# A four-layer conditioned block on one core: a new order of TensorE's step, key weights on GpSimd, the second batch's parameters by TensorE

**Trace summary.** How to read it: one execution, slowest core, us unless ns; L and a number is a source line. 1 busy time by engine, 2 the same in 40 slices (tenths; PEclk the granted TensorE clock), 3 DMA queues, 4 the chain that set the end, 5 groups by cost and what they waited for, 6 DMA issues and landing times.

```text
span 404.6 us, 14909 instructions
## 1 busy us (share of the span) xinstructions
PE 370.2 (92%) x5706; PEld 281.0 (69%) x5706; DVE 319.0 (79%) x447; ACT 279.9 (69%) x593; POOL 191.6 (47%) x232
## 2 busy tenths in 40 slices
PE   4958989999999999999999998999999999998875
PEld 3526626787878778687877787878777687776652
DVE  1565677989889888989888989889899988986611
ACT  2523544887787878778786887877777778776651
POOL 5533533554546453555555555545444554532221
PEclk9968999999999999999999999999999999999998
DMA  7583552355565655555554654545555555333321
GB/s 245 205 322 109 154 162 73 87 159 160 165 178 164 184 165 177 167 171 178 165 175 144 189 151 153 169 150 165 178 163 168 169 166 182 93 109 111 94 79 52
DMA packets 38216, 63.19 MB, mean 156 GB/s; under 512 B 8332, under 2 KB 17130, under 8 KB 37898
## 3 DMA queue, kind: packets, MB, share of 16 engines
q1 hardware_dynamic: 24474, 28.01, 25.6%
q10 hardware_dynamic: 13680, 34.30, 24.7%
HBM read 28.61 MB, written 8.50 MB: 92 GB/s over the span
## 4 chain that ended last, share of the span: by engine, by line
PE 61%; issue 12%; DMA 10%; POOL 8%; DVE 4%; ACT 3%; ACTq 1%; POOLq 0%; SPq 0%; DVEq 0%
PE ps_k L380 11%; PE ps_k L436 10%; DMA bc<-rows_dram 8%; PE ps L368 8%; PE ps_g L394 5%; PE ps_g L416 5%; PE ps_f L352 5%; PE ps_h L336 4%; PE ps_g L402 4%; PE ps_h L331 3%; POOL su L705 3%; PE ps_g L426 2%; POOL wu L731 2%; PE ps_g L357 2%; POOL wd L722 1%
## 5 line engine op out<-in xcount | busy, mean ns | idle before, releaser
L722 POOL TENSOR_TENSOR wd<-dpj,bc 128x128 f32<-128x128 f32 x32 | 14.6, 458 | 117.4 <-DMA bc<-rows_dram 110.2
L855 DVE SCALAR_TENSOR_TENSOR wk<-w3s,pa,bc 128x256 f32<-128x256 f32 x64 | 64.8, 1051 | 2.4 <-DMA bc<-rows_dram 2.4
L436 PE MATMUL ps_k<-su,wo 128*128 128x256 f32 x256 | 64.0, 392 | 1.2 <-ACT su L610 1.2
L380 PE MATMUL ps_k<-wk,x 128*128 128x256 f32 x256 | 62.6, 389 | 0.0
L368 PE MATMUL ps<-x,w 128*128 128x256 f32 x256 | 61.1, 382 | 1.0 <-DVE x L863 0.9
L699 POOL TENSOR_TENSOR x<-x,yc 128x512 f32<-128x512 f32 x32 | 40.8, 1274 | 38.3 <-DVE yc L869 38.3
L436 PEld LDWEIGHTS ps_k<-su,wo 128*128 128x128 f32 x256 | 45.9, 189 | 16.9 <-issue 10.7
L380 PEld LDWEIGHTS ps_k<-wk,x 128*128 128x128 f32 x256 | 47.2, 195 | 6.4 <-issue 1.0
L368 PEld LDWEIGHTS ps<-x,w 128*128 128x128 f32 x256 | 46.8, 192 | 7.0 <-ACT w L564 1.3
L590 ACT ACTIVATE y<-ps,cols,pa 128x256 f32<-128x256 f32 x64 | 32.7, 561 | 26.5 <-PE ps L368 26.3
L705 POOL TENSOR_TENSOR su<-su,sinv 128x512 f32<-128x512 f32 x32 | 33.7, 1052 | 27.6 <-DVE sinv L910 27.5
(11 more groups left out here) (94 smaller groups left out, 726.4 us busy)
## 6 DMA issues: line engine op xcount, KB each, us to landing
bc<-rows_dram ACTq DMA_DIRECT2D x30, 448.0 KB, 4.8
bk<-ct SPq DMA_DIRECT2D x128, 64.0 KB, 2.4
vx<-vt SPq DMA_DIRECT2D x128, 64.0 KB, 1.9
bv<-vx SPq DMA_DIRECT2D x128, 64.0 KB, 2.0
outT<-su ACTq DMA_DIRECT2D x32, 256.0 KB, 2.3
xin<-xT ACTq DMA_DIRECT2D x30, 256.0 KB, 3.7
su<-wdec ACTq DMA_DIRECT2D x1, 1935.0 KB, 9.0
su<-wdec ACTq DMA_DIRECT2D x1, 1920.0 KB, 9.9
```

The lines of the kernel that those rows point to most:

```text
L380: mm = pe.matmul(ps_k[:, a * D:(a + 1) * D], x2[:, slot, c * S + a * P:c * S + (a + 1) * P], wk[:, par, c, :], start=(c == 0), stop=(c == ...
L436: mm = pe.matmul(ps_o[:, o * S:(o + 1) * S], wo[:, par, c, o * P:(o + 1) * P], ot[:, c * S:(c + 1) * S], start=(c == 0), stop=(c == C - 1) ...
L855: ins = dve.scalar_tensor_tensor(out=wk[:, par, c, :], in0=wks[:, c, :], scalar=pa[:, PA_STYLEK + c:PA_STYLEK + c + 1], in1=bc[:, par, R_D ...
```

**Timings so far.**

| | before |
|---|---|
| median of 3 runs | 404.87 us (402.84 to 406.77) |
| profiled execution, its own time | 406.49 us |
| its span | 404.6 us |
| TensorE (PE) busy | 370.2 us, 92% |
| VectorE (DVE) busy | 319.0 us, 79% |
| ScalarE (ACT) busy | 279.9 us, 69% |
| GpSimd (POOL) busy | 191.6 us, 47% |
| 100 to 200 us: PE, DVE, ACT, POOL busy | 97.71, 89.54, 78.07, 53.10 us |
| 20 to 40 us: PE busy, granted clock | 13.50 us, 0.74 |
| mean granted TensorE clock | 0.984 |

**Computes.**

```python
x = x + L0(x)   # dg, db, ug, ub = cond @ gammas, betas; w_down = dproj*dg + db; w_up = uproj*ug + ub
                # L0 = relu(x @ w_down) @ w_up + x                        (256 -> 64 -> 256)
x = x + L1(x)   # styles = cond @ aff1.T/sqrt(128) + b; clip((x*styles) @ w1.T * demod + bias, -256, 256)
x = x + L2(x)   # kx = modulated_linear(x); q = k = v = kx in 16 heads of 16
                # attention over the 16 heads of one token; then modulated_linear again
x = x + L3(x)   # U = cond @ W_dec + b_dec, 257 x 30; param = U @ V; x @ param[:256] + param[256]
# modulated_linear: style = s @ aff.T + b; w_mod = w*style; w_mod *= rsqrt(sum(w_mod^2) + eps); x @ w_mod.T + b
```

**Change tried.** TensorE's full step was: down and last layer's first half, scores, attend, up and last layer's second half, output projection, turn of the attended, first layer, turn of the probabilities, keys. It becomes: down, scores, output projection, attend, up, keys, turn, first layer, turn. The orders on the other engines follow: the turned probabilities are taken at the start of the next step, as are the clamp and the sum of the first layer. From the first full step on, the key weights are made by GpSimd in two passes; in the fill steps VectorE still makes them. The second batch's rows come from a product on TensorE against a broadcast condition, and the first two batches' key demodulation from a product with the identity. The third and fourth batches' rows are fetched by SyncE.

```diff
@@ SyncE
-            sp.dma_start(rows_dram, rows[:, :]).then_inc(rows_out, 16)
-            sp.wait_ge(rows_out, 16)
-            sp.dma_start(bc[:, 0, R_DK:], rows_dram[0:1, R_DK:].to_broadcast([P, D])).then_inc(bc_in[0], 16)
-            sp.dma_start(bc[:, 1, :], rows_dram[1:2, :].to_broadcast([P, NROW])).then_inc(bc_in[1], 16)
+            sp.dma_start(rows_dram[:, R_DK:], rows[:, R_DK:]).then_inc(rows_out, 16)
+            sp.wait_ge(rows_out, 32)
+            for b in (2, 3):
+                after(sp, wd_ready, b - 2)
+                after(sp, wu_ready, b - 2)
+                sp.dma_start(bc[:, b - 2, :], rows_dram[b:b + 1, :].to_broadcast([P, NROW])).then_inc(bc_in[b - 2], 16)
@@ TensorE, fill
+            def second_scales():
+                pe.wait_ge(su_act, SA_ROWS)
+                pe.matmul(ps_g[:, 2, 0:2 * HID], second, gbd, start=True, stop=True)
+                pe.matmul(ps_l, second, gbu, start=True, stop=True).then_inc(su_pe, 1)
+
+            def first_key_demodulations():
+                pe.wait_ge(su_dve, SU_ROWS)
+                for b in range(2):
+                    mm = pe.matmul(ps_g[:, 0, b * D:(b + 1) * D], idn[0:B, b:b + 1].to_broadcast([B, P]), rows[:, R_DK:R_DK + D],
+                                   start=True, stop=True)
+                mm.then_inc(su_pe, 1)
...
+                if i == -4:
+                    second_scales()
                 l1(i + 4)
                 if i == -4:
+                    first_key_demodulations()
+                    pe.wait_ge(bc1_ready, 2)
                     variances(ps_l, 2, x2[:, 1, :])
@@ TensorE, step
+                if has(i - 1) and i < B:
+                    out_proj(i - 1, (j + 1) % 2)
                 if has(i):
                     attend(i, j % 2)
                 if has(i + 4) or has(i - 2):
                     up_and_l3_out(i + 4, i - 2)
-                if has(i - 1) and i < B:
-                    out_proj(i - 1, (j + 1) % 2)
+                if has(i + 3):
+                    key(i + 3, (j + 3) % UNROLL, (j + 1) % 2)
                 if has(i):
                     turn(i)
                 if has(i + 4):
                     l1(i + 4)
                 if has(i + 1):
                     turn_probs(i + 1)
-                if has(i + 3):
-                    key(i + 3, (j + 3) % UNROLL, (j + 1) % 2)
@@ ScalarE, step: the new order
put_parameters(i+4), take_probs(i), relu(i+4), r(i-2), exp(i+1), z(i-1), make_w1(i+4), pair_keys(i+2), make_wo(i),
take_turned(i), store(i-2), loads(i+6), y(i+4)
@@ GpSimd
+            def make_wk(b, par):
+                after(pool, pa_ready, b)
+                after(pool, wk_ready, b - 1)
+                after(pool, key_done, b - 2)
+                pool.wait_ge(bc_in[par], pair_count(b - 2, par))
+                pool.tensor_tensor(wk[:, par, :, :], wks[:, :, :], bc[:, par, R_DK:R_DK + D].unsqueeze(1).to_broadcast([P, C, D]),
+                                   ALU.mult).then_inc(wk_half, 1)
+                after(pool, wk_half, b - 4)
+                pool.tensor_tensor(wk[:, par, :, :], wk[:, par, :, :], pa[:, PA_STYLEK:PA_STYLEK + C].unsqueeze(2).to_broadcast([P, C, D]),
+                                   ALU.mult).then_inc(wk_ready, 1)
@@ GpSimd, step: the new order
make_wk(i+4), make_x2(i+3), scale_down(i+5), make_x3(i-1), probs(i+1), scale_up(i+5)
@@ VectorE, step: the new order
clip(i+3), softmax_max(i+1), softmax_shift(i+1), softmax_sum(i+1), softmax_inverse(i+1), turn_attended(i), make_x1(i+4),
make_out(i-2), take_keys(i+3), turn_keys(i+3), turn_values(i+3)
```

More of the change, by code:

```diff
@@ L137, in build @@
         ld_gamma, ld_wdec = sem("ld_gamma"), [sem("ld_wdec0"), sem("ld_wdec1")]
-        bc0_ready = sem("bc0_ready")
+        bc0_ready, bc1_ready = sem("bc0_ready"), sem("bc1_ready")
         rows_out = sem("rows_out")
@@ L148, in build @@
         pa_ready, pb_ready, w1_ready, wo_ready = sem("pa_ready"), sem("pb_ready"), sem("w1_ready"), sem("wo_ready")
-        wd_half, wu_half = sem("wd_half"), sem("wu_half")
+        wd_half, wu_half, wk_half = sem("wd_half"), sem("wu_half"), sem("wk_half")
         wd_ready, wu_ready, wk_ready = sem("wd_ready"), sem("wu_ready"), sem("wk_ready")
@@ L187, in build @@
         SA_SQK, SA_SQ, SA_ROOTK, SA_ROWS, SA_STY, SA_PA0, SA_ROOT1, SA_ROOTO = 1, 2, 3, 4, 5, 6, 7, 8
-        SP_STY, SP_BC0, SP_VARK, SP_ROWS, SP_VAR1, SP_VARO, SP_LAST = 1, 2, 3, 4, 5, 6, 7
+        SP_STY, SP_BC0, SP_VARK, SP_ROWS, SP_VAR1, SP_BC1, SP_DK, SP_VARO, SP_LAST = 1, 2, 3, 4, 5, 6, 7, 8, 9
         FIRST, LAST = 8, 26
@@ L228, in _ @@
             sp.wait_ge(su_act, SA_ROWS)
+            sp.dma_start(rows_dram[:, 0:R_DK], rows[:, 0:R_DK]).then_inc(rows_out, 16)
             sp.wait_ge(su_dve, SU_ROWS)
-            sp.dma_start(rows_dram, rows[:, :]).then_inc(rows_out, 16)
-            sp.wait_ge(rows_out, 16)
-            sp.dma_start(bc[:, 0, R_DK:], rows_dram[0:1, R_DK:].to_broadcast([P, D])).then_inc(bc_in[0], 16)
-            sp.dma_start(bc[:, 1, :], rows_dram[1:2, :].to_broadcast([P, NROW])).then_inc(bc_in[1], 16)
+            sp.dma_start(rows_dram[:, R_DK:], rows[:, R_DK:]).then_inc(rows_out, 16)
[4 more added lines that the diff above has]
+                sp.dma_start(bc[:, b - 2, :], rows_dram[b:b + 1, :].to_broadcast([P, NROW])).then_inc(bc_in[b - 2], 16)
             def keys_to_diagonal(b, slot):
@@ L274, in _ @@
             mm.then_inc(su_pe, 1)
-            first = cond[:, 0:1].to_broadcast([CD, P])
+            first, second = (cond[:, b:b + 1].to_broadcast([CD, P]) for b in range(2))
             pe.wait_ge(ld_gamma, 16)
@@ L463, in step @@
                     out_proj(i - 1, (j + 1) % 2)
-                if i == 0:
+                if i == 2:
                     pe.wait_ge(su_dve, SU_LAST)
@@ L552, in pair_keys, with put_parameters @@
                 ins.then_inc(km_ready, 1)
-            def make_w1(b):
+            def put_parameters(b):
                 after(act, wk_ready, b - 1)
@@ L560, in make_w1 @@
                     act.copy(pa[:, :], pa_all[:, bass.ds(b, 1), :].rearrange("p o n -> p (o n)")).then_inc(pa_ready, 1)
+            def make_w1(b):
+                if not isinstance(b, int) or b > 0:
                     after(act, pa_ready, b)
@@ L627, in loads @@
                     load_x(b, par)
-                    load_bc(b, par)
+                    if isinstance(b, int) and b == 4:
+                        act.wait_ge(rows_out, 32)
+                    if not isinstance(b, int) or b >= 4:
+                        load_bc(b, par)
             def fill(i, j):
@@ L633, in fill @@
                     put_styles()
+                put_parameters(i + 4)
                 make_w1(i + 4)
@@ L636, in fill @@
                     root(0, SU_VAR1)
+                    act.wait_ge(su_pe, SP_BC1)
+                    act.copy(bc[:, 1, 0:2 * HID], ps_g[:, 2, 0:2 * HID]).then_inc(bc1_ready, 1)
+                    act.copy(bc[:, 1, R_UG:R_UG + 2 * D], ps_l).then_inc(bc1_ready, 1)
                     put_demodulation()
@@ L647, in fill @@
                 loads(i + 6, j % 2)
-                if has(i + 1):
-                    take_probs(i + 1)
             def step(i, j):
@@ L657, in step @@
                 if has(i + 4):
+                    put_parameters(i + 4)
+                if has(i):
+                    take_probs(i)
+                if has(i + 4):
                     relu(i + 4)
@@ L660, in step @@
                     r(i - 2, j % 2)
+                if has(i + 1):
+                    exp(i + 1)
                 if isinstance(i, int) and i == 1:
                     make_wo(0, 0)
+                if has(i - 1) and not (isinstance(i, int) and i == B):
+                    z(i - 1, (j + 1) % 2)
+                if has(i + 4):
+                    make_w1(i + 4)
+                if has(i + 2):
+                    pair_keys(i + 2)
                 if has(i) and not (isinstance(i, int) and i == 0):
                     make_wo(i, j % 2)
[L665 to L672, removed]
                 if has(i):
                     take_turned(i)
[L675 to L678, removed]
                 if has(i - 2):
@@ L681, in step @@
                 loads(i + 6, j % 2)
+                if has(i + 4):
+                    y(i + 4)
             steps(act, step)
@@ L713, in make_x3 @@
                 pool.tensor_tensor(x3[:, par, :], x2[:, slot, :], zz, ALU.add).then_inc(x3_ready, 1)
+            def make_wk(b, par):
[8 more added lines that the diff above has]
+                                   ALU.mult).then_inc(wk_ready, 1)
             both = [P, C, HID]
             def scale_down(b, par):
-                if not isinstance(b, int) or b > 0:
-                    pool.wait_ge(bc_in[par], pair_count(b, par))
+                if isinstance(b, int) and b == 1:
+                    pool.wait_ge(bc1_ready, 1)
+                elif not isinstance(b, int) or b > 1:
+                    pool.wait_ge(bc_in[par], pair_count(b - 2, par))
                 row = bc[:, par, :]
```

(32 more changed lines are left out.)

**After the run.** Run time went up by 0.71%.

The changed kernel took 407.63 us (median of 20 runs) against 405.31 us for the kernel before (20 runs). The ratio is 1.0071, with a 95% interval of 1.0047 to 1.0095: slower by some 0.7%, where 389 us had been forecast. Ratios in this text leave out slow runs, such as one of the changed kernel at 473.29 us with a granted clock of 0.77. The profiled execution of the changed kernel took 408.23 us, with a span of 406.4 us (before: 404.6 us).

A forecast was written before the change was run, and what follows sets the result against it. The prediction took TensorE's own order of work to bound the steady part. From 405 us it took 11 us for the full steps and 5 us for the start, giving 389 us, range 378 to 400 us.

The forecast's parts named there:

- 11 us less in the full steps: Steady part: 0.4 us saved in each of some 28 full steps, 11 us in all.
- 5 us less at the start: Start: most of TensorE's 4.3 us wait goes and the third batch's rows come earlier; 5 us saved, net of a stall.
- the 4.3 us wait for the second batch's down weights: Start: TensorE waits once for these weights, 4.3 us; most of that was to go.
- a possible new stall: Start: the first output projection comes sooner after the decoder's bias; netted into the 5 us saving, no size of its own.
- The change leaves TensorE's own work as it is: Steady part: TensorE's work stays the same; of 10.79 us a step on average, about 0.54 us is waiting.
- the undisturbed step of 10.25 us: Steady part before the change: the step from 194.33 to 204.58 us, set against the average step of 10.79 us.
- 0.4 us a step: Full steps: saving counted with each producer ending 1 to 2 us before TensorE needs it; 0.4 us in some 28 steps.
- the argument on GpSimd: Key weights: 2.1 us a step leave VectorE, 2.3 us go to GpSimd, which fits at about 8 us of 10.25.
- the case against the forecast: GpSimd's longer queue becomes the bound at 11.2 us a step, about 411 us; slower by over 1%: chance 0.12.

**Why the prediction was wrong.**

The forecast was 389 us: 11 us less in the full steps, 5 us less at the start. Measured were 407.63 us against 405.31. The direction was wrong, and one cause is enough to turn it: TensorE waits 6.5 us in the second full step for the first output weights and then runs at the lower clock. With those weights made earlier, and nothing else changed, the kernel took 399.66 us, 8.0 us less, and 1.2% less than the kernel before. In that kernel the start did save 4.0 us (the sixth batch's first layer at 71.93 instead of 75.95 us), about the 5 that were forecast; what still kept it 10.7 us above the forecast lies in the full steps, which brought 4.3 us instead of 11, and at the end, which cost 1.3 us.

**The start, forecast at −5 us, came to +5.1 us** by the sixth batch's first layer (81.06 instead of 75.95 us). The forecast took the 4.3 us wait for the second batch's down weights as saved, "net of a possible new stall where the first output projection now comes sooner after the decoder's bias". The saving was there: the second batch's first layer starts 6.3 us earlier, at 26.62 instead of 32.88 us. 3.7 us of it are lost by the fifth batch's first layer. The third batch's down product waits 2.0 us, and behind that wait the keys take 3.78 us instead of 1.99 and the first layer 2.81 instead of 1.89, with the granted clock at 0.50 from 34 to 37 us. The kernel before had this slow stretch one batch earlier (0.50 from 25 to 33 us, keys 3.78 us), so part of the 6.3 us was only put off. What failed is the stall, which was named and given no size of its own. It could have been sized from the trace of before: there the first output weights were made from 71.79 to 72.70 us, behind the decoder's bias, and the scores of that step, after which the projection was to come now, ended at 71.2 us. Bring the scores forward by the 5 us that the start was to save, and TensorE stands at 66 us before weights that come at 72.7. So it was: the scores ended at 66.4 us, the weights were made from 72.01 to 72.92 us. As an estimate they could have come some 3 us sooner, since the bias ended 2.8 us earlier than before (68.66 instead of 71.47 us), but ScalarE's new order put the exponential ahead of them. What the start saved ended in this wait, and 1.8 us more went into the projection at the lower clock (3.78 instead of 2.0 us).

**"The change leaves TensorE's own work as it is" was the wrong step in the steady part.** The forecast took the undisturbed step of 10.25 us of the kernel before as the floor of the new order too. The floor of the new order is 10.59 us. The stages are the same, but attend takes 1.03 us behind the output projection instead of 0.89 behind the scores, and the keys take 1.92 us behind the up stage instead of 1.73 behind a turn. In the traces' forms, scores and attend use 128 rows by 32 columns of the array, up 64 rows by 128 columns and the last layer's second half 34 by 128; the output projection, the keys and the first layer use all 128 by 128. The new order goes from whole-array stages to the others and back once more in a step. That this is the cause was shown by a single small matmul: placed between two whole-array stages it made each step 0.42 us longer, placed among its like 0.09 us. And with the output projection at the head of the step, where the whole-array stages stand together, the undisturbed step was 10.26 us again.

The Trainium skill, TensorEngine Tiling (Array Packing), Key Properties, says that changing the tiling mode drains TensorE. The runs fit that, and give what the page has no figure for: 0.14 to 0.19 us at the entry to a stage, 0.33 us for there and back.

**The waits did go, as forecast.** The mean step of 10.78 us lay 0.53 us above the floor of 10.25; 0.31 us of that shows in the trace as idle time of TensorE (5.74 us between 100 and 300 us), and where the rest lay was not followed up. In the new order TensorE is busy without a gap between 200 and 300 us, and the mean step of 10.60 us is at its floor: the forecast had counted on 0.4 us a step from this, and 0.52 us went. But 0.34 us came back as the longer floor, so 0.18 us a step was left: 4.6 us over 26 steps, where 11 us had been forecast.

**Half of the argument on GpSimd was right, and beside the point.** GpSimd's passes for the key weights took 1288 and 1105 ns, 2.4 us against the estimated 2.3, and they fitted; GpSimd's queue never became the bound, as the case against the forecast had it. But taking them off VectorE brought nothing in the full steps: with the key weights on VectorE in this order and the first output weights early, the step was 10.58 us and the kernel took 399.80 us; with them on GpSimd it was 10.59 and 399.66 us.

**The end cost 1.3 us more**, 49.5 us from the last batch's first layer instead of 48.2, by the chains. TensorE was granted 0.89 of its clock between 380 and 406.4 us, and the last layer's first half took 1.92 us in two of the last steps, at 377.82 and 387.39 us, where it had taken 1.02 us at the same places of the kernel before, whose clock stayed at 1.00 up to 400 us. With the first output weights early the clock fell there too (0.84 between 370 and 380 us); why it falls was not tried.

**What to carry to other kernels.**

Before an order of stages is taken over, time its undisturbed step again: count where neighbouring matmuls change the part of the array that they use, and put the price of each entry into the floor. Where a stage moves earlier in a steady loop, look at its first turn by itself: what makes its one-off inputs, when they come now, what the new orders of the other engines put ahead of them, and when the engine would want them; a late one-off costs its wait and some time at the lower clock behind it. A saving at the start counts only as far as the next thing that the start waits for.

**What the runs showed of the hardware.**

A single matmul of 128 rows by 32 columns with 64 columns streamed, with no data to wait for, cost 0.42 us between whole-array stages: fifteen times the 0.028 us that one of the 32-column matmuls takes in its stage (0.89 us for 32 matmuls, 64 records).

VectorE and GpSimd held each other up where they ran side by side. In the changed kernel the decoder's bias took 3.27 us on VectorE beside GpSimd's key weights, GpSimd's second pass 2.83 us beside the bias, and the clamp 1.26 us beside that pass. With the bias moved clear of them the three took 2.16, 1.10 and 0.69 us, the clamp still beside GpSimd's passes; where it stood clear of them, at 74.91 us, it took 0.43. The times fit one another end to end: the bias, started at 65.39 us, ends at 68.66, 2.0 us after GpSimd's first pass (66.64); GpSimd's second pass ends at 69.56, 0.9 us after the bias. The Trainium skill, SBUF — State Buffer, "SBUF: two separate sides", describes this as a port pair that the two share under an exclusive lock, which one instruction holds to its end. The times of the bias and of GpSimd's passes agree with that. Some 1.1 us of the wait for the first output weights (3.27 − 2.16) may come from it; that is read from the traces, and no run separated it.
